# Attention on one core: one maximum-pass tile behind each transposed score tile, diagonal tiles grouped, reciprocals beside the runs of value products

## The chip, the cores and the metric

The program runs on one core of one Trainium2 chip. The time is that of one execution on the device in microseconds, from the first to the last instruction and what lies around them. In a profile, TensorE is PE (and PEld for its weight loads), VectorE DVE, ScalarE ACT, GpSimd POOL and SyncE SP.

## The reference, cut to what matters

```python
xn = layernorm(x)                                  # x: (4, 2048, 512) fp32
q, k, v = xn @ W_q.T, xn @ W_k.T, xn @ W_v.T       # 16 heads of 32 channels
scores = where(causal, q @ k.T, -inf)              # 2048 x 2048 per head
ctx = softmax(scores / sqrt(32)) @ v
attn = ctx @ W_o.T + b_o
# and a gated feed-forward part on the same xn:
r = sigmoid(mix_r @ W_r.T); ffn = r * (relu(mix_k @ W_k.T) ** 2 @ W_v2.T)
out = x + attn + ffn
```

The weights are scaled so that scores are large, so the softmax needs its row maximum, and the products of scores run on pairs of rounded and residual numbers.

## The kernel before

Three stages follow one another: `project_and_ffn` (projections and feed-forward, about the first 1,150 us), `attention` (up to about 3,470 us) and `project_out`. The change touches `attention` alone.

Attention works through 16 groups (4 sequences times 4 groups of 4 heads). In a group, queries come in four blocks j = 0 to 3 of 512. Block j has 4(j+1) steps, one for each 128 keys, 40 steps in a group. In each step TensorE makes one transposed score tile (128 keys by up to 512 queries) for each of the 4 heads (`scores`, line 952; on the diagonal a mask product at 958 follows), ScalarE takes its exponential (815), and TensorE multiplies the probabilities with the values (`weigh`) and with ones for the row sums (`total`), both through line 967. GpSimd first adds the probability tiles of two steps (790), so that one `total` serves a pair. The value products of two steps and the row sums of an earlier pair stand together in one run, in every even step between its second and third transposed tile. I number a run by its step.

The softmax subtracts a row maximum, which must be known before the transposed tiles are made. So there is a second pass ahead of it, the maximum pass. `ENTRY` lists its tiles: for block j, head h, 128 queries r and key block c, a tile of 128 queries by up to 512 keys (`entry`, line 936). Tiles with c < j are full (512 wide); those with c = j are diagonal, 128 to 512 wide, and need a mask. VectorE reduces each to a column of `m_part` (871 for full, 876 for diagonal tiles). After the last tile of a block it reduces to the negated maximum (882); an entry `(j,)` then transposes it to a row (928), VectorE copies it (863), and four DMAs on SP's queue (`store_m`, 705) put it into the spare row of the query stack. The first transposed tile of block j waits for that (`m_ld[j]`, line 947). A group has 160 tiles and 4 transposes. They go through three banks (`mx`), so a tile waits until VectorE has read the one three before it. The transposed tiles have three banks of their own (`sT`).

The pass runs `AHEAD` entries ahead. `share_out` places the entries in the 40 steps of a group, five pieces a step (around the transposed tiles, with piece 2 behind the run). Before, it does so with a small model: up to three in a piece, often right behind the run. The first 8 steps (`PEEL`) stand outside the loop, whose body holds 80 steps (two groups), so its jump lies at step 8 of every second group.

At the end of a block, ScalarE copies the output (831) and three steps after its end the sums (837); VectorE takes the reciprocal in four parts (898), here in the four steps from the third after the end, behind the step's tiles; GpSimd multiplies (797), seven steps after the end; SP stores the result (`store_o`, 724).

SP's queue runs in program order. For each block of a group: the store of the block before, the four row copies `store_m` (for j = 0 those of block 2 of the same group), a wait for the end of the block's score products, and the loads of queries for the group after next. The last store of a pair of groups stands at the end of the loop's body. GpSimd's order in a step is the pair of tiles in odd steps, then the product of line 797, if one is due.

## Time and profile before

| | us |
|---|---|
| median of 3 runs | 3667.04 (3665.07 to 3668.88) |
| the profiled execution | 3667.66 |
| its span, first to last instruction | 3665.9 |
| TensorE busy | 3540.4 |
| VectorE busy | 2267.7 |
| granted clock, mean of the execution | 0.979 |

The sums below are made against the profiled execution. Times in the rows are microseconds from the start of its span. A matmul's busy time includes its way through the array, so the distance of two starts says more than a duration. An idle stretch is given in brackets with what ended it. The rows of the trace are mostly from group 3, from the run of its step 0 at 1638.48 to that of the next group at 1777.29.

### The profile page before, as it was taken

To read this page: it belongs to the slowest core of one execution; us is meant where nothing else is said; L and a number is where in the kernel's file an instruction comes from. 1 tells how busy PE (TensorE), PEld (TensorE's weight loads), DVE (VectorE), ACT (ScalarE), POOL (GpSimd) and SP (SyncE) were. 2 spreads that over 40 slices of the span, in tenths; PEclk is the share of its full clock that TensorE was granted. 3 is DMA by queue.
4 is the path that set the end of the run, shared out by engine and by line. 5 is a ranking of instruction groups with operands and counts; after the bars stand their busy time and mean duration, and the time that the engine had idled before them with its cause. 6 is when DMAs were issued, how large, how long until landed. Compare 5 with 4: busy or idle time off the path is not lost. (4 is left out here: it accounts for less than half of the span.)

```text
span 3665.9 us, 68037 instructions
## 1 busy us (share of the span) xinstructions
PE 3540.4 (97%) x19536; PEld 2163.0 (59%) x19536; DVE 2267.7 (62%) x4925; ACT 1726.9 (47%) x3368; POOL 1579.1 (43%) x597
## 2 busy tenths in 40 slices
PE   7999999999997999999999999999999999999799
PEld 5887887887885554454445445444444545545377
DVE  6545555554554777677677677677777777677122
ACT  4333333333332455555555555555555555555521
POOL 1112212212113356555555555555555555555543
PEclk9999999999997899999999999999999999999899
DMA  4342342343345431231222322322322312300177
GB/s 152 115 127 82 108 132 85 103 133 88 97 133 105 93 79 47 62 79 45 65 64 50 75 54 52 80 47 52 81 51 55 79 48 62 79 10 10 46 269 256
DMA packets 219876, 315.99 MB, mean 86 GB/s; under 512 B 17632, under 2 KB 84192, under 8 KB 219488
## 3 DMA queue, kind: packets, MB, share of 16 engines
q1 hardware_dynamic: 211040, 294.46, 30.9%
q10 hardware_dynamic: 8448, 16.78, 1.2%
q8 instruction: 192, 3.15, 0.4%
q14 instruction: 196, 1.61, 0.2%
HBM read 176.43 MB, written 134.22 MB: 85 GB/s over the span
## 5 line engine op out<-in xcount | busy, mean ns | idle before, releaser
L815 ACT ACTIVATE probs<-scores_t 128x512 f32<-128x512 f32 (+3 forms) x2560 | 1208.3, 541 | 1028.5 <-PE scores_t L958 511.7
L790 POOL TENSOR_TENSOR probs<-probs 128x2048 f32<-128x2048 f32 (+1 forms) x320 | 1183.2, 3697 | 1039.3 <-PE o_ps L967 970.8
L871 DVE TENSOR_REDUCE m_part<-scores 128x1 f32<-128x512 f32 x1536 | 991.9, 680 | 363.7 <-PE scores L936 360.2
L936 PE MATMUL scores<-k_stack,q_stack 96*128 96x512 f32 (+2 forms) x2560 | 959.7, 431 | 35.0 <-DMA v_group<-v_all 18.9
L952 PE MATMUL scores_t<-q_stack,k_stack 97*128 97x512 f32 (+2 forms) x2560 | 912.8, 399 | 39.2 <-issue 20.6
L936 PEld LDWEIGHTS scores<-k_stack,q_stack 96*128 96x128 f32 x2560 | 462.7, 192 | 512.5 <-issue 214.1
L876 DVE CUSTOM_DVE_ANT_0 junk<-scores,tri 128x128 f32<-128x128 f32 (+3 forms) x1024 | 482.9, 484 | 259.6 <-PE scores L936 253.7
L952 PEld LDWEIGHTS scores_t<-q_stack,k_stack 97*128 97x128 f32 x2560 | 483.5, 192 | 154.2 <-ACT probs L815 84.5
L967 PE MATMUL o_ps<-probs,v_group 128*32 128x512 f32 (+3 forms) x5120 | 550.6, 549 | 0.0
L210 POOL TENSOR_TENSOR x_block<-x_block,bias 128x512 f32<-128x512 f32 x68 | 136.9, 2042 | 624.8 <-DVE xn L328 624.8
L464 PE MATMUL ring<-a_hi,w_hi 128*128 128x512 f32 x768 | 305.6, 398 | 9.6 <-DVE a_lo L368 4.7
L967 PE MATMUL s_ps<-probs,ones 128*32 128x512 f32 (+1 forms) x2560 | 307.0, 551 | 0.4 <-POOL probs L790 0.4
L464 PE MATMUL ring<-a_lo,w_hi 128*128 128x512 f32 x768 | 304.5, 397 | 0.0
L464 PE MATMUL ring<-a_hi,w_lo 128*128 128x512 f32 x768 | 304.4, 396 | 0.0
L967 PEld LDWEIGHTS o_ps<-probs,v_group 128*32 128x32 f32 x5120 | 135.6, 111 | 244.6 <-issue 156.3
L898 DVE RECIPROCAL s_sb<-s_sb 128x128 f32<-128x128 f32 x256 | 239.1, 941 | 57.4 <-ACT s_sb L837 56.0
L958 PE MATMUL scores_t<-tri_b,ident_b 128*128 128x128 bf16 x1024 | 239.3, 234 | 0.0
L264 ACT ACTIVATE st_hi<-ring 128x512 fp32r<-128x512 f32 x128 | 76.4, 600 | 313.6 <-PE ring L464 308.9
L464 PE MATMUL ring<-w_hi,b_hi 128*128 128x512 f32 x512 | 208.3, 407 | 2.0 <-DVE st_lo L355 2.0
L221 POOL TENSOR_TENSOR f_out<-f_out,x_block 128x512 f32<-128x512 f32 x64 | 81.9, 1293 | 297.4 <-DVE f_out L438 297.2
L464 PE MATMUL ring<-w_hi,b_lo 128*128 128x512 f32 x512 | 202.5, 395 | 0.0
L464 PE MATMUL ring<-w_lo,b_hi 128*128 128x512 f32 x512 | 202.3, 395 | 0.0
(87 smaller groups left out, 3330.6 us busy)
## 6 DMA issues: line engine op xcount, KB each, us to landing
q_stack<-q_hi SPq DMA_DIRECT2D x128, 256.0 KB, 4.4
k_stack<-k_hi SPq DMA_DIRECT2D x128, 256.0 KB, 5.7
x_block<-in_x SPq DMA_DIRECT2D x17, 1024.0 KB, 6.9
q_hi<-st_hi SPq DMA_DIRECT2D x64, 256.0 KB, 2.6
q_lo<-st_lo SPq DMA_DIRECT2D x64, 256.0 KB, 3.1
k_hi<-st_hi SPq DMA_DIRECT2D x64, 256.0 KB, 3.3
k_lo<-st_lo SPq DMA_DIRECT2D x64, 256.0 KB, 4.0
v_all<-v_st SPq DMA_DIRECT2D x64, 256.0 KB, 2.6
```

The lines of the kernel that those rows point to most:

```text
L210: nc.gpsimd.tensor_tensor(buf[:, t, :], buf[:, t, :], bias[:], ALU.add).then_inc(res_done, 1)
L221: nc.gpsimd.tensor_tensor(f_out[c % 2][:], f_out[c % 2][:], xb[blk % 2][:, t, :], ALU.add).then_inc(part_done, 1)
L464: last = nc.tensor.matmul(out[:], lhs, rhs, start=(k == 0), stop=(k == len(pairs) - 1))
L790: nc.gpsimd.tensor_tensor(even[:, :, col:], even[:, :, col:], odd[:, :, col:], ALU.add)\
L815: nc.scalar.activation(pr[x % NPR][:, h, col:], sT[bank(x * HG + h, PAIR * HG)][:, col:], ACT.Exp, scale=SCALE).then_inc(ex_done, 1)
L871: nc.vector.tensor_reduce(dst, mx[s][:], AX_X, ALU.max).then_inc(mx_freed, 1)
L876: nc.vector.tensor_tensor_reduce(out=junk[s][:, 0:w], in0=mx[s][:, 0:w], in1=tri[:, BLK - w:BLK], scale=1.0, scalar=MASKED, op0=ALU.add, o ...
L898: nc.vector.reciprocal(sums, sums).then_inc(rc_done, 1)
L936: nc.tensor.matmul(dst[:, 0:w], qs[mpar][0:QK_ROWS, h, q0:q0 + P], ks[mpar][0:QK_ROWS, h, c * BLK:c * BLK + w], start=True, stop=True)\
L952: last = nc.tensor.matmul(dst[:, col:], ks[par][0:QK_ROWS + 1, h, kt * P:(kt + 1) * P], qs[par][0:QK_ROWS + 1, h, j * BLK + col:(j + 1) * ...
L958: last = nc.tensor.matmul(dst[:, d:d + P], ident_b[:], tri_b[:], start=False, stop=True, skip_group_check=True)
L967: last = nc.tensor.matmul(dst[h * HD:(h + 1) * HD, col:], lhs[h], pr[x % NPR][:, h, col:], start=(kt == 0), stop=(kt >= STEPS[j] - (1 if d ...
```

## The change

The order of the maximum pass is written out instead of computed. `share_out` now gives one tile to each of pieces 0, 1, 3 and 4 of every step (behind each transposed tile) and none to piece 2; a transpose of a maximum rides along with a tile. In `ENTRY`, the diagonal tiles of a block stand together, ordered by width, and for blocks 2 and 3 they are put in after 26 full tiles, so that they fall beside the diagonal steps of the transposed tiles. `AHEAD` goes from 84 to 92, the transpose of a block's maximum comes 9 tiles into the next block and not 6, `PEEL` goes from 8 to 12. The four reciprocals of a block stand 5, 7, 8 and 9 steps after its end, between the second and the third tile of the step, and GpSimd's product stands 10 steps after it and not 7. Nothing is computed otherwise than before, and no instruction is added.

```diff
--- before.py
+++ after.py
@@ -524,65 +524,36 @@
     NX = 3
 
 
-    ENTRY = []
+    ENTRY, FIRST_OF, LAST_OF = [], [], []
     for j in range(NB):
-        chunks = [(j, h, r, c) for h in range(HG) for r in range(TT) for c in range(j + 1)]
-        ENTRY += chunks[:2 * NX] + ([(j - 1,)] if j else []) + chunks[2 * NX:]
+        full = [(j, h, r, c) for h in range(HG) for r in range(TT) for c in range(j)]
+        cut = [0, 0, 26, 26][j]
+        chunks = full[:cut] + [(j, h, r, j) for r in range(TT) for h in range(HG)] + full[cut:]
+        FIRST_OF.append(chunks[0])
+        LAST_OF.append(chunks[-1])
+        ENTRY += chunks[:3 * NX] + ([(j - 1,)] if j else []) + chunks[3 * NX:]
     ENTRY.append((NB - 1,))
     NENT = len(ENTRY)
 
     TAKEN = [sum(len(x) > 1 for x in ENTRY[:e + 1]) for e in range(NENT)]
     NTAKE = TAKEN[-1]
-    AHEAD = 84
+    AHEAD = 92
     ROWS_AHEAD = sum(len(x) == 1 for x in ENTRY[:AHEAD])
 
+    INVERT_AT = (5, 7, 8, 9)
+
     def share_out():
 
 
-
-        LATENCY = 250
-        pieces = []
+        out, begun = [], AHEAD
         for n in range(NSTEP):
-            j = max(j for j in range(NB) if S0[j] <= n)
-            r = n - S0[j] - j * TT
-            w = BLK - max(r, 0) * P
-            qk = (max(w, 2 * P) + (P if r >= 0 else 0)) / 2.4 + 50
-            invert = 870 if 2 <= n - S0[j] <= TT + 1 else 0
-            pieces += [(qk, invert), (qk, 0), (3 * (4 * w / 2.4 + 70) if n % 2 == 0 else 0, 0), (qk, 0), (qk, 0)]
-        entries = ENTRY[AHEAD:] + ENTRY[:AHEAD]
-
-        def cost(x):
-            return 200 if len(x) == 1 else 30 + (BLK if x[3] < x[0] else (x[2] + 1) * P) / 0.96
-
-        def place(rate, slack):
-            out, begun, now, dve, spare, freed, neg = [], 0, 0, 0, 0, [0] * NX, 0
-            for own, invert in pieces:
-                now += own
-                dve = max(dve, now) + invert if invert else dve
-                spare += own * rate - invert
+            for piece in range(5):
                 first = begun
-                while begun < NENT and spare >= 0:
-                    x = entries[begun]
-                    ready = max(freed[-NX] + LATENCY / 2, neg + LATENCY / 2 if len(x) == 1 else 0)
-                    if now + slack < ready:
-                        break
-                    now = max(now, ready)
-                    spare -= cost(x)
-                    mm = P / 2.4 if len(x) == 1 else max(BLK if x[3] < x[0] else (x[2] + 1) * P, 2 * P) / 2.4
-                    now += mm
-                    dve = max(dve, now + LATENCY) + cost(x)
-                    freed.append(dve)
-                    if x[1:] == (HG - 1, TT - 1, x[0]):
-                        neg = dve = dve + 330
+                if piece != 2:
                     begun += 1
-                out.append((AHEAD + first, AHEAD + begun))
-            return out
-
-        for slack in range(0, 1000, 50):
-            for percent in range(50, 125):
-                out = place(percent / 100, slack)
-                if out[-1][1] >= AHEAD + NENT:
-                    return out
+                    while len(ENTRY[begun % NENT]) == 1:
+                        begun += 1
+                out.append((first, begun))
         return out
 
     SHARE = share_out()
@@ -603,7 +574,7 @@
 
 
 
-    PEEL = 8
+    PEEL = 12
     NPAIRS = NG // 2
     PAIR = 2 * NSTEP
 
@@ -789,7 +760,7 @@
                         even, odd = pr[(x - 1) % NPR], pr[x % NPR]
                         nc.gpsimd.tensor_tensor(even[:, :, col:], even[:, :, col:], odd[:, :, col:], ALU.add)\
                             .then_inc(pair_done, 1)
-                    u = unit_ended(x - 7, last)
+                    u = unit_ended(x - 10, last)
                     if u is not None:
 
                         pool.wait_ge(rc_done, (g0 * NB + u + 1) * TT)
@@ -863,7 +834,7 @@
                         nc.vector.tensor_copy(m_row[j % 2][:], mx[s][0:HG * TT, 0:P]).then_inc(row_done, 1)
                         return
                     j, h, r, c = ENTRY[e]
-                    if (h, r, c) == (0, 0, 0) and not (first and j == 0):
+                    if ENTRY[e] == FIRST_OF[j] and not (first and j == 0):
 
                         dve.wait_ge(neg_done, mg * NB + j)
                     dst = m_part[:, h * TT + r, c:c + 1]
@@ -876,7 +847,7 @@
                         nc.vector.tensor_tensor_reduce(
                             out=junk[s][:, 0:w], in0=mx[s][:, 0:w], in1=tri[:, BLK - w:BLK], scale=1.0,
                             scalar=MASKED, op0=ALU.add, op1=ALU.max, accum_out=dst).then_inc(mx_freed, 1)
-                    if (h, r, c) == (HG - 1, TT - 1, j):
+                    if ENTRY[e] == LAST_OF[j]:
 
                         dve.wait_ge(mx_freed, mg * NTAKE + TAKEN[e])
                         nc.vector.tensor_reduce(m_neg[j % 2][:], m_part[:, :, 0:j + 1], AX_X, ALU.max,
@@ -886,16 +857,18 @@
                     take(0, 0, e, first=True)
 
                 def at(g0, x, last, peeled=False):
-                    for piece in entries_of(x, last, peeled):
-                        for over, e in piece:
-                            take(g0, over, e, first=peeled)
+                    entries = entries_of(x, last, peeled)
+                    for over, e in entries[0] + entries[1]:
+                        take(g0, over, e, first=peeled)
                     for piece in range(TT):
 
-                        u = unit_ended(x - 3 - piece, last)
+                        u = unit_ended(x - INVERT_AT[piece], last)
                         if u is not None:
                             dve.wait_ge(s_cp, g0 * NB + u + 1)
                             sums = s_sb[u % 2][:, piece * P:(piece + 1) * P]
                             nc.vector.reciprocal(sums, sums).then_inc(rc_done, 1)
+                    for over, e in entries[2] + entries[3] + entries[4]:
+                        take(g0, over, e, first=peeled)
 
                 for x in range(PEEL):
                     at(0, x, False, peeled=True)
@@ -928,7 +901,7 @@
                         nc.tensor.transpose(dst[0:HG * TT, 0:P], m_neg[j % 2][:], ident[:]).then_inc(mm_done, 1)
                         return
                     j, h, r, c = ENTRY[e]
-                    if (h, r, c) == (0, 0, 0):
+                    if ENTRY[e] == FIRST_OF[j]:
                         pe.wait_ge(kv_ld[mpar][j], (i + over // 2 + 1) * 64)
                         pe.wait_ge(q_ld[mpar][j], (i + over // 2 + 1) * 48)
                     w = BLK if c < j else max((r + 1) * P, 2 * P)
```

## Rows read from the trace of the kernel before

**Rows 1.** The page, section 1: busy us (share of the span), instructions of TensorE.
```profile
PE 3540.4 (97%) x19536; PEld 2163.0 (59%) x19536; DVE 2267.7 (62%) x4925; ACT 1726.9 (47%) x3368; POOL 1579.1 (43%) x597
```

**Rows 2.** Waits of the whole span: engine, line, releaser, us in total, times, longest.
```profile
PEld scores L936 <- DVE m_part L871: 180.7, 467, 1.6
```

**Rows 3.** Windows: length, busy (instructions) of PE, PEld, DVE, ACT, POOL; clock, DMA share, GB/s.
```profile
1638.48:1777.29 138.81, 137.34 (x869) 69.13 (x869) 101.57 (x249) 79.30 (x169) 78.98 (x24) 1.00 0.28 62
1777.29:1921.62 144.33, 138.94 (x869) 69.65 (x868) 101.26 (x249) 79.35 (x169) 78.89 (x24) 0.98 0.27 60
```

**Rows 4.** The same view for line 967 alone: length, PE, PEld, clock, DMA share, GB/s.
```profile
1638.48:1777.29 138.81, 48.81 (x480) 13.37 (x481) 1.00 0.28 62
```

**Rows 5.** TensorE's timeline: start, us, engine, line, operation, names, shapes, count.
```profile
1676.90 0.63 PE L952 MATMUL scores_t<-q_stack,k_stack 97*128 97x512 f32 x2
1677.37 0.40 PE L936 MATMUL scores<-k_stack,q_stack 96*128 96x512 f32 x1
...
1678.37 1.04 PE L967 MATMUL s_ps<-probs,ones 128*32 128x512 f32 x8
1679.34 0.98 PE L936 MATMUL scores<-k_stack,q_stack 96*128 96x512 f32 x3
1680.16 0.62 PE L952 MATMUL scores_t<-q_stack,k_stack 97*128 97x512 f32 x2
1680.75 0.50 PE L936 MATMUL scores<-k_stack,q_stack 96*128 96x512 f32 x1
```

**Rows 6.** VectorE's timeline in the same score part.
```profile
1680.61 1.88 DVE L871 TENSOR_REDUCE m_part<-scores 128x1 f32<-128x512 f32 x3
1682.41 0.28 DVE L876 CUSTOM_DVE_ANT_0 junk<-scores,tri 128x128 f32<-128x128 f32 x1
```

**Rows 7.** Timeline where VectorE was idle when its tile was issued.
```profile
1752.88 0.80 PE L936 MATMUL scores<-k_stack,q_stack 96*128 96x512 f32 x3
...
1753.32 0.69 DVE L871 TENSOR_REDUCE m_part<-scores 128x1 f32<-128x512 f32 x1 [0.18 <-PE scores L936]
```

**Rows 8.** VectorE's timeline: the negated maximum; a reciprocal and the tile behind it.
```profile
1709.69 0.22 DVE L882 TENSOR_REDUCE m_neg<-m_part 128x16 f32<-128x64 f32 x1
...
1662.28 0.94 DVE L898 RECIPROCAL s_sb<-s_sb 128x128 f32<-128x128 f32 x1
1663.13 1.22 DVE L871 TENSOR_REDUCE m_part<-scores 128x1 f32<-128x512 f32 x2
```

**Rows 9.** TensorE's timeline: a narrow diagonal tile, a transposed tile, its mask.
```profile
1767.68 0.36 PE L936 MATMUL scores<-k_stack,q_stack 96*128 96x256 f32 x1
1767.88 0.34 PE L952 MATMUL scores_t<-q_stack,k_stack 97*128 97x384 f32 x1
1768.06 0.23 PE L958 MATMUL scores_t<-tri_b,ident_b 128*128 128x128 bf16 x1
```

**Rows 10.** The timeline of SP's DMA issues at step 6.
```profile
1664.37 0.38 SPq L724 DMA_DIRECT2D ctx_t<-o_norm  x1
1664.90 2.46 SPq L705 DMA_DIRECT2D q_stack<-m_row  x4
```

**Rows 11.** TensorE's timeline: the run of step 10.
```profile
1671.15 1.39 PE L967 MATMUL o_ps<-probs,v_group 128*32 128x512 f32 x12
```

**Rows 12.** GpSimd's timeline at steps 9 and 10.
```profile
1672.32 3.47 POOL L790 TENSOR_TENSOR probs<-probs 128x1536 f32<-128x1536 f32 x1 [2.32 <-PE o_ps L967]
1675.76 1.29 POOL L797 TENSOR_TENSOR o_norm<-o_sb,s_sb 128x512 f32<-128x512 f32 x1
```

**Rows 13.** The DMA view of 1667.9 to 1668.3: busy tenths in 40 slices.
```profile
DMA  0000050000010202020000000000000000000000
```

**Rows 14.** The loop's jump: TensorE's timeline, then windows (length, busy engines, clock, DMA).
```profile
1522.45 0.79 PE L952 MATMUL scores_t<-q_stack,k_stack 97*128 97x512 f32 x1 [3.46 <-issue]
...
1519.00:1522.40 3.40, 0.00 (x0) 0.00 (x0) 2.57 (x5) 0.91 (x2) 0.91 (x1) 0.69 0.27 87
1522.50:1527.00 4.50, 4.50 (x20) 1.54 (x24) 0.00 (x0) 1.19 (x2) 0.98 (x1) 0.50 0.36 88
```

## The prediction

> **What bounds the kernel now.** I read the page first. TensorE is busy for 97% of the span [rows 1]. The waits then say where it stops: its weight loads for a maximum-pass tile (line 936) wait 180.7 us for VectorE to free a bank (line 871) [rows 2], though VectorE is busy for only 101.6 of the 138.8 us of a group [rows 3]. The two hold each other up through three banks. TensorE's busy time hides this, since a product that ran early covers the wait for the next.
>
> So I cut the attention stage into its natural periods. One pass over a group of four heads takes 138.8 us in the odd groups and 144.3 us in the even ones [rows 3]. Within a group the work repeats every two steps: a run of value products and row sums (line 967), then a score part with eight transposed score tiles and the maximum-pass tiles. The runs are busy 48.8 us of a group [rows 4]. The end of each of the 20 runs overlaps the next product by 0.07 us (a run ends at 1678.37 + 1.04 = 1679.41, the next product starts at 1679.34) [rows 5], so the runs take 47.4 us and the score parts 138.8 - 47.4 = 91.4 us. The change leaves the runs as they are. It can only shorten or lengthen score parts, and it moves one thing beside them: the normalisation on GpSimd.
>
> **The score part when every tile is full.** The change gives most score parts eight full tiles, one behind each transposed tile. I count from the part's first product. That product holds TensorE 0.34 us and the following ones 0.24 (three start-to-start in 0.82) [rows 5], so the first maximum tile is issued at 0.34. VectorE starts on it 0.44 later [rows 7], at 0.78, and takes 0.60 per full tile (three from 1680.61 to 1682.41) [rows 6]. It frees tiles at 1.38, 1.98, 2.58, 3.18 and 3.78. A tile that has to wait is issued 0.14 after the release (1680.61 to 1680.75) [rows 5, 6]. TensorE alone would manage a pair every 0.47. Tile 8 needs tile 5's bank and goes at 3.92, and the run begins 0.33 after it (1677.37 to 1677.70) or up to 0.1 later when it had to wait [rows 5]. Score part: **4.3 us**, bound by VectorE, which then idles through most of the run.
>
> **The other score parts of the new order**, by the same reckoning from this base:
> - Steps 4, 12, 14, 24, 26, 32, 34 (named by their run): 4.3 each, 30.1 together (the diagonal tiles in some are full width or come last).
> - Steps 0, 28: the last tile of a block is followed by the negated maximum on VectorE and its wait, about 0.38 more (0.22 for the operation [rows 8] and an estimated 0.16 for the two waits around it); with the masks in step 0, 4.9 and 4.7.
> - Step 2: one row transpose more, a cast of some 0.25: 4.6. Step 38: 4.2.
> - Steps 6, 10 and 30 hold a reciprocal in the middle (those at steps 7, 11 and 31). It holds VectorE 0.85 (1662.28 to 1663.13) [rows 8]: 5.15, 5.0, and 5.4 with the row transpose. The other reciprocals stand beside a run, where VectorE has over 1.5 us free, and cost nothing; without that cover each would cost 0.85.
> - Steps 8 and 36: diagonal tiles beside diagonal tiles. VectorE is quick there (0.28 us busy for the narrowest [rows 6]) and TensorE sets the pace, at 0.42 for a narrow tile, a transposed tile and its mask (1767.68 to 1767.88 to 1768.06 and 0.04 to the next) [rows 9]: 3.65 each. Steps 18, 20, 22, likewise with wider tiles, a reciprocal or a maximum in them: 4.0, 4.35, 3.9.
> - Step 16: the row transpose of the last block follows that block's last full tile directly, so TensorE waits for VectorE (tile 4 is done at 3.18, the maximum at about 3.6) and starts the remaining four tiles only then: 5.55.
>
> The sum is 30.1 + 4.9 + 4.7 + 4.6 + 4.2 + 5.15 + 5.0 + 5.4 + 7.3 + 12.25 + 5.55 = 89.2 us, against 91.4. **The even spread gains 2.3 us a group**, as the same 164 tiles need VectorE either way and the slow full tiles are now next to each other. A slip of 0.1 in each part would be 2, so I keep 0.3 to 4.3. Over groups 1 to 14: -32 us (-4 to -60). In group 0 the twelve peeled steps now hold 101 tiles and not 89, all paced by VectorE, some +2, and its remaining steps gain 3.5; the last group loses about what it gains. Ends together: -1.
>
> **What is moved, and what is queued behind it.** The product of output and reciprocal (line 797) goes from seven steps after the end of a block to ten. A group's last block ends at step 39, so it was done at step 6 of the next group and is now at step 9. Step 9 is odd, and there GpSimd first adds its pair of probability tiles, which waits for the run of step 10. SP's queue stores this result (line 724) and only behind that issues the four row copies of block 2 (line 705), which step 12's first score product waits for (line 947, with everything behind it on TensorE). Before, the store was issued at 1664.37 and the copies from 1664.90 [rows 10], and they had landed nearly nine microseconds before the need. After, the trace itself shows the place it moves to: the run of step 10 starts at 1671.15 [rows 11], the pair is added from 1672.32, and the product that follows it runs from 1675.76 to 1677.05 [rows 12]; it is now block 0's, and will be the previous group's. Then, by the distances on SP: store at 1677.24, first copy 0.53 later, the fourth 1.9 after that (four issues in 2.46) [rows 10], at 1679.7. Its packets are last seen at 1668.08, 1.3 us after its issue at about 1666.8 [rows 13]. The row is there at **1681.0**. In the new order the first product of step 12 would be due at 1671.15 + 2.5 (run) + 2.95 (six tiles, up to the seventh transposed one) = 1676.6, near the 1676.9 of before [rows 5]. TensorE stands still for 4.4 us. Of the landing no row gives an end by itself; between 0 and 2.5 us the stall is 3.1 to 5.6, and I take 4.4.
>
> The idle time has a second price. At the loop's jump TensorE is idle 3.46 us; the granted clock falls to 0.69 on average in it and is 0.50 (1.2 GHz) in the 4.5 us after [rows 14]. The even groups are 144.3 - 138.8 = 5.5 us longer for an idle stretch of 3.6, so the clock costs 1.9. A stall of 4.4 will bring the same: restart 0.9 slower, the short run of step 12 1.4 slower, less 0.8 for the reciprocal at step 11, which the stall now covers: 4.4 + 0.9 + 1.4 - 0.8. **Per group 5.9 us** (4.0 without the clock, 7.2 with the late landing).
>
> Fifteen groups have it (not group 0). In nine (the odd ones and 14) it is new: 9 x 5.9 = +53. In the six with the loop's jump, which the change moves from step 8 to step 12 (PEEL 12), fetch and stall run side by side. SP's own jump adds 0.4, so they cost 6.4 where the jump cost 5.5: 6 x 0.9 = +5.
>
> The Trainium skill, "DMA: Bandwidth & Descriptors", section "Anatomy of one DMA", gives a DMA a fixed cost of about 2.0 us, measured on another issuing path. By it the stall would be 0.7 longer, an estimate of 15 x 0.7 = 10 us on top; the packets of the row copies speak for 1.3.
>
> **Sum.** The profiled execution took 3667.66 us (span 3665.9; the median of the runs is 3667.04). 3667.7 - 32 - 1 + 53 + 5 = **3692.7 us**, slower by 0.7%.
>
> **Rivals.**
> - *The rows are in time* (it ends faster): if the row copies did not stand behind the store, or the product on GpSimd ran before the pair of step 9, no stall would form, and 3667.7 - 33 = 3635. The turning point is the row's landing before 1676.6, 4.4 us earlier than I reckon. The queues run in program order in every group seen here, against it. 0.10.
> - *The spread gains as much as the stall costs*: if the full score part came out at 4.1 and the mixed ones shorter too, some 6 us a group, 3640 + 25 = about 3665. The pace of 0.60 on VectorE speaks against it. 0.12.
> - *The spread gains nothing*: the full tiles side by side are slower than reckoned, or further stretches at the lower clock follow the stall. 3725 to 3740. 0.10.
> - *The clock holds through the stall*: 9 x 1.9 less, 3675; within the range. All jumps here speak against it.
>
> **Chances.** The forecast, 3675 to 3720, has 0.68. A measurement of this kernel can tell about 0.2% (7 us) from no change. Faster by more: 0.10 and a third of the second rival, 0.14. Within: 0.10. Slower: 0.76. The range that leaves out the first rival and half of the third runs from 3656 to 3722.
>
> **What would show it.** The chain: TensorE waiting for the row copy before step 12's first score product, some 4 us, 15 times; SP's store of the output directly ahead of it, and GpSimd's product behind the pair of 1536 columns. The clock at 0.5 behind it. Score parts of 4.3 us with VectorE back to back, and 5.5 at step 16. If the wait on the row copies is absent, the forecast is wrong from that step on; if the score parts of full tiles are under 4.0 or over 4.6, the first term is.

## The result, and the profile after

The changed kernel takes 3739.06 us (median of four, 3736.40 to 3747.15) against 3666.19 (3665.07 to 3668.88): a ratio of **1.0201** (95% interval 1.0184 to 1.0219), slower by 73 us. The prediction was 3692.7 with a range to 3722. The sign and the stall are as predicted; the time lies beyond the range. The profiled execution took 3747.15 us with a span of 3745.4; it is the slowest of the four, 8 us above their median.

The page, section 1, busy times of the engines (the view of [rows 1], now after the change; "answers" means this throughout):

```profile
PE 3521.7 (94%) x19536; PEld 2173.7 (58%) x19536; DVE 2294.6 (61%) x4925; ACT 1738.3 (46%) x3368; POOL 1579.6 (42%) x597
```

TensorE is 19 us less busy in a span 80 us longer, so the new time is idle time of TensorE. The waits of the whole span, first TensorE's own, then its weight loads' (answers [rows 2]):

```profile
PE scores_t L925 <- DMA q_stack<-m_row: 82.6, 16, 6.4
PE scores L901 <- DVE m_neg L853: 23.0, 16, 1.5
PE scores L909 <- DVE m_part L842: 22.0, 47, 0.7
...
PEld scores L909 <- DVE m_part L842: 131.9, 418, 1.1
```

The first row is the predicted stall: line 925 is the score product, `m_row` the row copies. Fifteen of its 16 waits, 77 us, stand at step 12; the other, 5.6 us, is the first product of the stage, which waits about as long before the change (5.0). The weight loads wait less for VectorE than before (131.9 for 180.7), as the even spread was meant to bring. The second row is a wait of 1.4 us at step 17 of every group; the third holds waits of 0.5 us at step 8 and 0.7 at step 32, again in nearly every group.

The windows of groups 3 and 4 (answers [rows 3]):

```profile
1656.01:1802.35 146.34, 137.00 (x870) 69.94 (x869) 103.75 (x251) 79.97 (x169) 78.92 (x24) 0.97 0.27 60
1802.35:1949.19 146.84, 136.84 (x866) 70.44 (x865) 101.84 (x245) 79.72 (x168) 78.96 (x24) 0.95 0.25 58
```

The two windows are each one group, from the run of its step 0 to that of the next. From ScalarE's first exponential of one group to that of the next, which is how the groups are counted from here on, the odd groups take 144.2 us on average (138.9 before), the even ones from 2 to 12 146.9 (144.4 before). The clock is below 1.00 in both kinds now; before it was only in the even ones.

The stall of group 3. TensorE's timeline (answers [rows 5, 11]):

```profile
1689.11 1.71 PE L940 MATMUL o_ps<-probs,v_group 128*32 128x512 f32 x16
...
1694.17 0.49 PE L909 MATMUL scores<-k_stack,q_stack 96*128 96x512 f32 x1
1699.36 0.79 PE L925 MATMUL scores_t<-q_stack,k_stack 97*128 97x512 f32 x1 [4.71 <-DMA q_stack<-m_row]
```

GpSimd's and SP's timelines there, SP's again in group 4 (the even kind), and the DMA view of 1697.5 to 1699.6 (answers [rows 10, 12, 13]):

```profile
1690.29 3.48 POOL L761 TENSOR_TENSOR probs<-probs 128x1536 f32<-128x1536 f32 x1 [1.83 <-PE o_ps L940]
1693.72 1.29 POOL L768 TENSOR_TENSOR o_norm<-o_sb,s_sb 128x512 f32<-128x512 f32 x1
...
1695.21 0.38 SPq L695 DMA_DIRECT2D ctx_t<-o_norm  x1
1695.74 2.46 SPq L676 DMA_DIRECT2D q_stack<-m_row  x4
...
1841.54 0.38 SPq L695 DMA_DIRECT2D ctx_t<-o_norm  x1
1842.44 3.08 SPq L676 DMA_DIRECT2D q_stack<-m_row  x4
```
```profile
DMA  0010000000000010000000000010000000000094
```

Pair, product, store, four row copies, then TensorE: the chain of the prediction, link by link. The fourth copy's packets stand in the 27th slice of 0.0525 us, at 1698.9, 1.3 us after its issue at about 1697.6; TensorE starts 0.5 later. In group 4 the jump of the loop falls into it: the copies start 0.90 after the store and not 0.53, and take 3.08 us to issue and not 2.46. There the wait is 6.44:

```profile
1847.59 0.79 PE L925 MATMUL scores_t<-q_stack,k_stack 97*128 97x512 f32 x1 [6.44 <-DMA q_stack<-m_row]
```

The granted clock around that stall (windows: length, busy of PE, PEld, DVE, ACT, POOL, clock, DMA, GB/s):

```profile
1694.65:1699.36 4.71, 0.01 (x1) 0.00 (x1) 2.09 (x7) 0.02 (x1) 0.36 (x1) 0.78 0.16 57
1699.36:1704.41 5.05, 5.05 (x29) 2.21 (x29) 2.24 (x3) 1.79 (x3) 1.27 (x1) 0.53 0.73 156
1704.41:1708.69 4.28, 4.28 (x20) 2.65 (x17) 3.56 (x6) 3.80 (x8) 0.00 (x0) 1.00 0.00 0
```

As at the loop's jump of before [rows 14], the five microseconds behind the idle time run near 1.2 GHz (0.53), and then 2.4 GHz comes back. I call this a low stretch. But TensorE also meets this behind much shorter waits. Its timeline at step 17 of the same group, where the clock held, and at step 32, where it fell:

```profile
1721.59 0.28 PE L901 MATMUL scores<-ident,m_neg 128*16 128x128 f32 x1 [1.44 <-DVE m_neg L853]
...
1771.44 0.50 PE L909 MATMUL scores<-k_stack,q_stack 96*128 96x512 f32 x1 [0.67 <-DVE m_part L842]
...
1772.35 3.62 PE L940 MATMUL o_ps<-probs,v_group 128*32 128x512 f32 x16
```

A run of 16 products takes 1.92 us at full clock and 3.62 in the last row. Such a second low stretch follows the wait of step 17 or of step 32 in seven of groups 1 to 14 (3, 4, 6, 8, 9, 11 and 14).

VectorE's timeline in the score parts of full tiles (answers [rows 6]); then, in a fence each, the window of group 0 after and before:

```profile
1705.13 4.87 DVE L842 TENSOR_REDUCE m_part<-scores 128x1 f32<-128x512 f32 x8 [2.10 <-PE scores L909]
```
```profile
1186.20:1365.80 179.60, 172.93 (x889) 86.16 (x888) 127.86 (x310) 81.16 (x167) 76.33 (x22) 0.85 0.37 77
```
```profile
1186.60:1354.60 168.00, 164.18 (x881) 84.11 (x882) 122.79 (x305) 80.19 (x167) 76.40 (x22) 0.88 0.40 83
```

Eight full tiles in 4.87 us, 0.61 each; these parts take 4.34 us as forecast (4.3). Group 0 is 11.6 us longer by these windows, at a granted clock of 0.85 and not 0.88.

### The profile page after: what moved, and what is told of

It reads as the page before. It is cut to its first block and busy times, and to the rows that moved or that the text cites. A ratio compares the mean times of both kernels' runs of the same rounds, so it can differ in the third digit from the quotient of the medians.

```text
span 3745.4 us, 68035 instructions
## 1 busy us (share of the span) xinstructions
PE 3521.7 (94%) x19536; PEld 2173.7 (58%) x19536; DVE 2294.6 (61%) x4925; ACT 1738.3 (46%) x3368; POOL 1579.6 (42%) x597
## 5 line engine op out<-in xcount | busy, mean ns | idle before, releaser
L842 DVE TENSOR_REDUCE m_part<-scores 128x1 f32<-128x512 f32 x1536 | 948.9, 681 | 370.9 <-PE scores L909 368.4
L909 PE MATMUL scores<-k_stack,q_stack 96*128 96x512 f32 (+2 forms) x2560 | 1086.8, 428 | 57.9 <-DVE m_part L842 22.0
L925 PE MATMUL scores_t<-q_stack,k_stack 97*128 97x512 f32 (+2 forms) x2560 | 1011.5, 398 | 86.8 <-DMA q_stack<-m_row 82.6
L925 PEld LDWEIGHTS scores_t<-q_stack,k_stack 97*128 97x128 f32 x2560 | 494.3, 193 | 428.0 <-issue 324.0
L847 DVE CUSTOM_DVE_ANT_0 junk<-scores,tri 128x128 f32<-128x128 f32 (+3 forms) x1024 | 465.4, 487 | 306.6 <-PE scores L909 294.8
L909 PEld LDWEIGHTS scores<-k_stack,q_stack 96*128 96x128 f32 x2560 | 507.1, 199 | 245.2 <-DVE m_part L842 131.9
L940 PE MATMUL o_ps<-probs,v_group 128*32 128x512 f32 (+3 forms) x5120 | 559.8, 557 | 0.0
L210 POOL TENSOR_TENSOR x_block<-x_block,bias 128x512 f32<-128x512 f32 x68 | 137.3, 2048 | 626.9 <-DVE xn L328 626.9
L940 PE MATMUL s_ps<-probs,ones 128*32 128x512 f32 (+1 forms) x2560 | 318.7, 570 | 0.4 <-POOL probs L761 0.4
L940 PEld LDWEIGHTS o_ps<-probs,v_group 128*32 128x32 f32 x5120 | 138.4, 113 | 258.8 <-issue 138.8
```

Source lines behind the costliest of these rows:

```text
L210: nc.gpsimd.tensor_tensor(buf[:, t, :], buf[:, t, :], bias[:], ALU.add).then_inc(res_done, 1)
L842: nc.vector.tensor_reduce(dst, mx[s][:], AX_X, ALU.max).then_inc(mx_freed, 1)
L847: nc.vector.tensor_tensor_reduce(out=junk[s][:, 0:w], in0=mx[s][:, 0:w], in1=tri[:, BLK - w:BLK], scale=1.0, scalar=MASKED, op0=ALU.add, o ...
L909: nc.tensor.matmul(dst[:, 0:w], qs[mpar][0:QK_ROWS, h, q0:q0 + P], ks[mpar][0:QK_ROWS, h, c * BLK:c * BLK + w], start=True, stop=True)\
L925: last = nc.tensor.matmul(dst[:, col:], ks[par][0:QK_ROWS + 1, h, kt * P:(kt + 1) * P], qs[par][0:QK_ROWS + 1, h, j * BLK + col:(j + 1) * ...
L940: last = nc.tensor.matmul(dst[h * HD:(h + 1) * HD, col:], lhs[h], pr[x % NPR][:, h, col:], start=(kt == 0), stop=(kt >= STEPS[j] - (1 if d ...
```

## The experiments

Each is timed against the kernel before on the same chip (medians 3667.4 to 3669.4). "Theory A" and "theory B" are those of the text ahead of each result.

**e1: the product one step earlier in the changed kernel.** The reciprocals of a step are taken in reverse with it, so that the oldest comes first.

```
-                    u = unit_ended(x - 10, last)
+                    u = unit_ended(x - 9, last)
-                    for piece in range(TT):
+                    for piece in reversed(range(TT)):
```

> The changed kernel with GpSimd's product 9 steps after the end of a block and not 10, so that a group's last one stands in step 8 (even), ahead of the pair of step 9. At step 8 the reciprocal of the older block is taken before that of the younger, so that the product's count holds. Theory A (the changed kernel is slow because TensorE waits at step 12 for the row copies queued behind the store): the 15 waits on the row copies in groups 1 to 15 vanish, an odd group falls from 143.3 us by about 6 to 137, the even ones keep the loop's jump and fall by 1 to 2, and the time is 3739 - 9 x 6 - 6 x 1.5 = about 3676. Theory B (the even spread of the tiles itself is slow, and the wait only uses time that VectorE needs anyway): the time stays over 3720 and another wait takes the place.

Measured: 3705.11 us (3692.84 to 3706.44), ratio 1.0091 (1.0072 to 1.0110). 34 us back, where A had 63; neither theory's time. The waits of the run:

```profile
PE scores_t L925 <- issue: 37.5, 6, 6.4
...
PE scores L901 <- DVE m_neg L853: 22.9, 16, 1.5
```

The wait on the row copies is gone from the loop; odd groups fall from 144.2 to 138.8, but the even ones stay at 147.4. Two things took its place: low stretches of the clock now stand behind the waits at steps 17 and 32 (nine of groups 1 to 14 have one; in the changed kernel seven), and the loop's jump, 6 times, costs 6.25 us of idle time where it cost 3.4 in the kernel before.

**e2: the four row copies ahead of the store in SP's queue, in the odd groups.**

```
-                            if u >= 1:
+                            if u >= 1 and u != NB:
                                 store_o(g0, u - 1)
...
+                                if u == NB:
+                                    store_o(g0, u - 1)
```

> The changed kernel with one swap on SP's queue, in odd groups only: the row copies of block 2 are issued before the store of the group's predecessor and not behind it. Even groups keep the order. Theory A: in the odd groups (8 of them) the wait at step 12 vanishes and each falls from about 143.3 to 137 us, even groups stay at 146 to 148; 3739 - 8 x 6 = about 3691. Theory B: odd and even groups stay as they are, within 2 us each.

Measured: 3704.74 us (3691.87 to 3712.73), ratio 1.0097 (1.0070 to 1.0124). Theory A had 3691.

```profile
PE scores_t L927 <- DMA q_stack<-m_row: 46.0, 8, 6.2
```

Of the 16 waits on the row copies these are left: the first of the stage, the six over the jump and that of group 14. None is in an odd group; these take 139.1 or 140.8 us, the even ones 145.6 to 147.9, much as in the changed kernel. That the store's place in the queue makes the stall is thereby shown without touching GpSimd. The gain is 14 us short of A's: every odd group now has a low stretch behind step 17 (139.1 us), and three of them have one behind step 32 too (140.8).

**e3 and e4: the late product alone, in the kernel before.** e4 moves only the jump; e3 moves the product as well.

```
-    PEEL = 8
+    PEEL = 12
```
```
-                    u = unit_ended(x - 7, last)
+                    u = unit_ended(x - 10, last)
```

> The kernel before, with its own order of tiles and its own reciprocals, but GpSimd's product 10 steps after the end of a block and 12 steps outside the loop. Theory A: the same wait on the row copies appears at step 12 in groups 1 to 15, 4 to 6 us each with the lower clock behind it, and the time rises by 9 x 6 + 6 x 1 = about 60 to 3726. Theory B: the late product costs nothing without the even spread, under 3680.

> The kernel before with 12 and not 8 steps outside the loop, and nothing else. It prices the place of the loop's jump and the first group's schedule. Theory A: the jump costs 5.5 us wherever it stands, and the time is within 5 us of the kernel before. Theory B (the loop's new place is what makes the first and the even groups of the changed kernel longer): 3685 or more, with even groups over 147 us.

Measured: e4 3671.28 us (3669.02 to 3674.93), ratio 1.0011 (1.0002 to 1.0021): the place of the jump alone costs next to nothing (4 us). e3 3748.57 us (3746.98 to 3749.11), ratio 1.0219 (1.0202 to 1.0236): 77 us over e4 for the product alone, more than the whole change (A had 3726). The windows of group 3 in e3, then in e4:

```profile
1645.70:1791.50 145.80, 139.42 (x869) 69.78 (x869) 101.48 (x248) 79.23 (x169) 78.89 (x24) 0.98 0.26 59
```
```profile
1639.60:1778.90 139.30, 137.25 (x869) 69.15 (x869) 101.38 (x248) 79.21 (x169) 78.88 (x24) 1.00 0.27 62
```

The odd groups are 7.0 us longer on average (146.3 and 139.3), with 4.3 us idle in each (34.3 us over eight). The even groups, where the stall lies over the jump, are 2.7 longer.

**e5: the new spread alone**, with the reciprocals, the product and the jump where they were.

```
-    PEEL = 12
+    PEEL = 8
-                    u = unit_ended(x - 10, last)
+                    u = unit_ended(x - 7, last)
-                        u = unit_ended(x - INVERT_AT[piece], last)
+                        u = unit_ended(x - 3 - piece, last)
```

The reciprocals also follow all tiles of a step again.

> The new order and placing of the tiles alone: reciprocals 3 to 6 steps after the end of a block behind all tiles of the step, GpSimd's product at 7, 8 steps outside the loop, all as before. No wait on the row copies is expected. Theory A (VectorE's 0.60 us per tile sets the score parts, so a reciprocal of 0.85 us in one is paid in full): about 11 more reciprocals stand in parts of full tiles than in e1_mul9, +9 us a group, less the 3 us that the loop's jump was longer there: 3705 + 14 x 9 - 6 x 3 = about 3810. Theory B (the even spread has slack for the reciprocals): within 15 us of 3705.

Measured: 3771.60 us (3770.09 to 3773.79), ratio 1.0278 (1.0261 to 1.0295), slower than the whole change although no row copy is late. The waits:

```profile
PE scores L907 <- DVE m_part L842: 47.0, 94, 0.9
PE scores L899 <- DVE m_neg L853: 35.7, 16, 2.3
```

Theory A is nearer, and too high by 38 us. With eight full tiles in a score part VectorE has no slack in it, and each reciprocal that falls there is paid for; the new spread needs the new places of the reciprocals.

**e6: the new places of the reciprocals alone**, in the kernel before, with the product at nine and the jump at twelve. As in e1 they stand between the second and the third tile of a step, the oldest first.

```
-                        u = unit_ended(x - 3 - piece, last)
+                        u = unit_ended(x - (5, 7, 8, 9)[piece], last)
```

> The old order and placing of the tiles, with the new places of the reciprocals (5, 7, 8 and 9 steps after the end, between second and third tile), GpSimd's product at 9 and 12 steps outside the loop. Against the kernel before with 12 steps outside the loop (3671.3). Theory A: 12 of 16 reciprocals leave the score parts for the runs, but the old placing had left room for them, so a group gains 0 to 3 us, while the loop's jump, which now meets SP's query loads at step 12, costs 3 us more in six groups: 3640 to 3690. Theory B (the reciprocals beside the runs are where a gain of the whole change would lie): under 3640.

Measured: 3673.29 us (3669.88 to 3675.89), ratio 1.0008 (0.9998 to 1.0017), 2 us from e4 and within theory A. The odd groups gain 0.9 us each and the even ones lose 1.8, as their jump is idle for 36.3 us over six here too. The old spread has little use for the new places.

**e7: 18 more products ahead of the wait of step 12, in the odd groups.** Their result is overwritten; they only keep TensorE at work while it would wait. The wait for a free bank (`ex_done`) moves ahead of them and of the wait on the row copies.

```
...
+                    if kt == 0 and h == 0 and j == 2 and over == 1:
+                        for _ in range(18):
+                            nc.tensor.matmul(dst[:], ks[par][0:QK_ROWS, h, 0:P],
+                                             qs[par][0:QK_ROWS, h, j * BLK:(j + 1) * BLK], start=True, stop=True)
...
```

> The changed kernel with 18 products of 512 columns (3.9 us at full clock) issued in the odd groups into the free bank just ahead of the wait on the row copies at step 12, so that TensorE works through most of the 4.7 us in which it stood idle. Their result is overwritten; nothing of the computation changes. Theory A (the lower clock behind the stall is a price of its own, 2 us): the stall ends at the same time, the clock stays at 1.0 behind it, and an odd group falls by about 2 us of its 143.3, unless the clock then falls at the next wait, in step 17, which would return 1.5. 3739 - 8 x 2 = 3723, with the second fall 3735. Theory B (the clock costs nothing, as VectorE sets the pace behind the stall): within 4 us of 3739.

Measured: 3734.64 us (3732.20 to 3735.71), ratio 1.0177 (1.0161 to 1.0192). The timeline of group 3:

```profile
1688.95 4.28 PE L924 MATMUL scores_t<-q_stack,k_stack 96*128 96x512 f32 x18
1693.74 0.50 PE L929 MATMUL scores_t<-q_stack,k_stack 97*128 97x512 f32 x1 [0.51 <-DMA q_stack<-m_row]
...
1694.88 0.86 PE L944 MATMUL o_ps<-probs,v_group 128*32 128x256 f32 x16
```

The windows of groups 3 and 5:

```profile
1649.50:1794.10 144.60, 140.46 (x886) 72.53 (x886) 103.22 (x249) 80.08 (x169) 78.96 (x24) 0.98 0.25 60
1939.40:2082.30 142.90, 138.70 (x886) 72.14 (x886) 103.21 (x249) 79.91 (x169) 78.96 (x24) 0.99 0.26 60
```

The time is theory A's for a second fall of the clock (3735). Behind the filled wait the clock stays up: a product takes 0.50 us and not 0.79, a run's 16 products 0.86 and not 1.51. Yet an odd group takes 144.3 us on average, as in the changed kernel (144.2). The clock falls later instead: behind step 17 in all seven, and behind step 32 in six of them. The one without the second fall takes 142.9. What is gained stands where no filler is: between the two traces 7 us in group 0 (172.7 for 179.6) and 6 in the even groups.

**e8: e1 with the last maximum row of block 3 four pieces later**; the four tiles that it had kept back follow two by two.

```
+        none, two = ((17, 3), (17, 4), (18, 0), (18, 1)), ((18, 3), (18, 4), (19, 0), (19, 1))
...
-                if piece != 2:
-                    begun += 1
+                tiles = 0 if piece == 2 or (n, piece) in none else 2 if (n, piece) in two else 1
...
```

> As e1_mul9, and the row transpose of block 3 no longer directly behind that block's last full tile: four pieces later (behind the third transposed tile of step 18), with the four narrow tiles of block 0 that would stand there made two by two after it. Theory A (TensorE waits 1.4 us there in every group, and the clock sometimes falls behind it): the wait on the negated maximum goes, 1.1 us a group and the low clock at step 17, 3705 - 15 x 1.1 - 8 = about 3680. Theory B (VectorE is the bound, another tile waits instead): 3700 or more.

Measured: 3673.94 us (3666.42 to 3681.30), ratio 1.0018 (1.0008 to 1.0028), 31 us under e1 (A had 3680). The wait on `m_neg` is gone, no low stretch is left at step 17, and odd groups take 137.6 on average. The 1.43 us of each such wait are not what was paid. The first window is group 5 of e1, its one odd group without a low stretch, and the second, in a fence of its own, group 5 of e8:

```profile
1940.10:2077.50 137.40, 133.07 (x868) 68.51 (x868) 103.05 (x249) 79.92 (x168) 78.99 (x24) 1.00 0.28 63
```
```profile
1930.60:2067.70 137.10, 133.91 (x868) 68.80 (x868) 102.97 (x249) 80.36 (x168) 79.03 (x24) 1.00 0.28 63
```

With the clock up, the wait's end is worth 0.3 us. The six odd groups of e1 with a low stretch take 139.1, 1.6 more each; e8 has two such groups (behind step 32). So in the odd groups 6.6 of the 8.7 us gained are clock. Of the rest between the traces, group 0 has 8 and the last group 6.6.

**e9: e1 with the jump at step 16**, away from SP's query loads.

```
-    PEEL = 12
+    PEEL = 16
```

> As e1_mul9 with 16 steps outside the loop, so that its jump lies at step 16. Theory A (the jump at step 12 takes 6.3 us in place of 3.4 because the fetch of instructions stands behind SP's loads of queries, issued a microsecond earlier): the jump is 3.4 to 3.8 us again, -17, and the first group a few us shorter, as its 16 peeled steps hold fewer tiles each: about 3683. Theory B (the new loop body is slower to fetch wherever it jumps): 3700 or more, with TensorE idle over 6 us at step 16.

Measured: 3684.60 us (3681.42 to 3690.48), ratio 1.0047 (1.0031 to 1.0064), 20 us under e1, as theory A had it (3683), but only in part for A's reason. Between the traces, 25 us apart, the six even groups with the jump give 8.4 (147.4 to 146.0 on average), as new waits of 0.7 and 0.5 us at steps 12 and 2 take back some of the 3 us of idle time saved in each. The odd groups give 9.2: from group 3 on none of them has a low stretch, though their waits at steps 17 and 32 are as long as in e1. Group 0 gives 8. The jump of group 4 in four kernels, each with SP's last query load (SPq) and TensorE's first product behind the jump (PE). First e1:

```profile
1833.09 0.89 SPq L658 DMA_DIRECT2D q_stack<-q_hi  x2
1834.18 0.32 SPq L658 DMA_DIRECT2D q_stack<-q_lo  x1
...
1840.55 0.79 PE L925 MATMUL scores_t<-q_stack,k_stack 97*128 97x512 f32 x1 [6.27 <-issue]
```

e4:

```profile
1810.38 0.32 SPq L687 DMA_DIRECT2D q_stack<-q_lo  x1
...
1821.62 1.22 PE L952 MATMUL scores_t<-q_stack,k_stack 97*128 97x512 f32 x2 [3.39 <-issue]
```

e6:

```profile
1814.49 0.32 SPq L687 DMA_DIRECT2D q_stack<-q_lo  x1
...
1820.96 1.22 PE L954 MATMUL scores_t<-q_stack,k_stack 97*128 97x512 f32 x2 [5.67 <-issue]
```

e9:

```profile
1822.53 0.32 SPq L658 DMA_DIRECT2D q_stack<-q_lo  x1
...
1839.40 0.50 PE L925 MATMUL scores_t<-q_stack,k_stack 97*128 97x512 f32 x1 [3.30 <-issue]
```

TensorE jumps where its idle time starts: at 1834.3, 1818.2, 1815.3 and 1836.1. Where that is within a microsecond of the last query load's issue (e1, e6) it stands still for 5.7 to 6.3 us; where the load is 8 or 14 us old (e4, e9), for 3.3 to 3.4.

**e10 and e11: what is left when the waits are taken away.** e10 is e8 with `PEEL = 16`, so the jump at step 16; e11 also takes two reciprocals each at steps five and seven behind a block's end, which puts them all beside a run.

```
-    INVERT_AT = (5, 7, 8, 9)
+    INVERT_AT = (5, 5, 7, 7)
```

> Both repairs on top of e1_mul9: the row transpose of block 3 four pieces later, and 16 steps outside the loop. Theory A (what was left of the loss was the wait behind block 3 and the long jump, and they are independent): 3705 - 31 - 20 = 3654, faster than the kernel before by 0.4%, with groups of 137 us (odd) and 142 to 144 (even). Theory B (the gains overlap, since each only moves the place where the clock falls): 3665 to 3675.

> As e10_row_peel16, with the reciprocals two by two at 5 and 7 steps after the end of a block, so that all stand in even steps beside a run. Theory A (a reciprocal in a score part costs its 0.85 us, and two fit beside a long run): the parts of steps 6, 10 and 30 lose 0.7 to 0.85 each, steps 4 and 28 gain up to 0.6 in return as their runs are too short or the pair too long: 0.5 to 2 us less a group, 8 to 30 us in all. Theory B (two in a row hold VectorE past the run): no gain or slower by up to 1 us a group.

Measured: e10 3662.03 us (3656.36 to 3668.96), ratio 0.9981 (0.9972 to 0.9990), between its two theories. e11 **3615.02 us** (3612.61 to 3615.41), ratio 0.9851 (0.9836 to 0.9866), 1.5% under the kernel before, and 47 us under e10 where theory A had 8 to 30. The window of group 3 in e10, and in the next fence those of groups 3 and 4 in e11:

```profile
1638.60:1775.50 136.90, 133.65 (x868) 68.47 (x867) 102.75 (x249) 80.36 (x169) 79.04 (x24) 1.00 0.28 63
```
```profile
1627.20:1761.60 134.40, 133.31 (x869) 68.31 (x867) 102.73 (x249) 80.46 (x169) 78.98 (x24) 1.00 0.28 64
1761.60:1903.00 141.40, 135.62 (x869) 68.98 (x870) 102.71 (x249) 80.45 (x168) 78.91 (x24) 0.99 0.26 61
```

The score parts of steps 6, 10, 18 and 30 shorten by 0.71, 0.69, 0.47 and 0.80 us: the reciprocals that had stood in the middle of them, one in each part, for the 0.85 us that [rows 8] has for one. That is 2.7 us a group, 43 us over 16. The even groups gain more (145.6 to 141.8 on average): in e10 three of them had a low stretch at step 32, in e11 none has.

**e12: e11 with the product at ten again**, to price the stall where nothing else stands near it.

> The e11 kernel (3615.0) with GpSimd's product ten steps after the end of a block again, and nothing else. It asks what the late product costs in the new order of the tiles when neither the loop's jump nor a wait behind block 3 stands close to it. Theory A: the late product costs the same in both orders, and its removal from the changed kernel brought back only 34 us because the jump and two other waits took its place. Then TensorE waits for the row copies in 15 groups, 4.5 to 5 us each, with the clock at half behind each wait, and the time is 3615 + 77 = 3692 (3680 to 3705), the 77 from e3 less e4. Theory B: in the new order the wait really costs only what its removal brought back: 3615 + 34 = 3649.

Measured: 3720.67 us (3719.59 to 3722.12), ratio 1.0140 (1.0123 to 1.0157), 106 us over e11: both theories are too low, A by 29 us and B by 72. TensorE's timeline at the stall of group 3:

```profile
1685.88 0.79 PE L929 MATMUL scores_t<-q_stack,k_stack 97*128 97x512 f32 x1 [4.59 <-DMA q_stack<-m_row]
...
1687.87 1.51 PE L944 MATMUL o_ps<-probs,v_group 128*32 128x256 f32 x16
```

The windows of groups 3 and 4:

```profile
1642.30:1783.70 141.40, 135.76 (x869) 69.33 (x867) 102.88 (x249) 80.44 (x168) 78.95 (x24) 0.98 0.26 61
1783.70:1932.50 148.80, 138.09 (x869) 69.82 (x870) 103.01 (x249) 80.68 (x168) 78.88 (x24) 0.97 0.25 58
```

An odd group is 7.0 us longer (141.4 for 134.4), all of it within one period of two steps: score part 5.4, of which 4.6 idle, the short run behind it 1.5, the next score part 0.2. The even groups, whose jump is now four steps away, pay 7.6 on average (149.4 for 141.8).

## Why the prediction was wrong, by its own steps

Measured from trace to trace, the change cost 79.5 us of span where the sum had 25. Each side is one execution, and that of the changed kernel is the slowest of its four, so some 6 us of the 79.5 are beyond what the medians have. The chain held. What failed are three terms: the price of the even groups ("so they cost 6.4"), the ends ("Ends together: -1"), and in the odd groups the spread's gain with low stretches of the clock that the sum put at nothing. By groups:

| groups | predicted | measured |
|---|---|---|
| 0 | -1.5 | +11.7 |
| 1 to 13, odd (7) | 7 x (5.9 - 2.3) = +25.2 | +37.2 |
| 2 to 12, even (6) | 6 x (0.9 - 2.3) = -8.4 | +15.2 |
| 14 | 5.9 - 2.3 = +3.6 | +9.2 |
| 15 | +5.9 | +4.3 |
| outside | 0 | +1.9 |

- **The stall: right in place, chain and count; the size right in the odd groups.** The first product of step 12 was due 5.5 us after the run of step 10 began and was (5.54). The row was reckoned 9.85 us after it and TensorE went on at 10.25, so the wait is 4.7 and not 4.4. In four odd groups it is the only low stretch; they take 143.1 to 143.3, which is 5.9 over the 137.3 of e9's odd groups. e12 gives 7.0 where no reciprocal is covered (I had 4.4 + 0.9 + 1.4 = 6.7). The even groups' jump, from which I took the price of the clock, is idle for 3.4 us on average and not 3.6.
- **The landing.** The Trainium skill, "DMA: Bandwidth & Descriptors", section "Anatomy of one DMA", has about 2.0 us fixed for a DMA that GpSimd issues; by it the stall here would have been 5.1, an estimate. From the fourth copy's issue to TensorE's start the trace has 1.76 us, between that and my 1.3.
- **The spread's gain: the term was too large.** With the clock up and no stall (e9), an odd group takes 137.3 against 138.8: 1.5, not 2.3. The full tiles were right (4.34 for 4.3), and so, within 0.15, were most others; but steps 2 (4.83 for 4.6), 20 (4.61 for 4.35), 24 (4.50 for 4.3), 30 (5.62 for 5.4) and 38 (4.38 for 4.2) were each longer. 0.8 x 7 = 5.6 of the 12.0 missed in the odd groups.
- **"TensorE waits for VectorE" at step 16: seen, and its price missed.** I wrote 5.55 for that part; it took 5.40. That the clock would fall behind a wait of 1.4 us, or of 0.7 at step 32, I put only into a rival ("further stretches at the lower clock follow the stall"). Groups 3, 9 and 11 have one and take 145.3 to 145.8: about 2.2 more each, 6.7 us. The time came out at the upper end of that rival, but its mechanism holds only a part of the miss.
- **The even groups: "so they cost 6.4" failed.** The stall over the jump is 5.8 us on average and up to 6.4, where 4.4 + 0.4 = 4.8 was reckoned: the row copies take longer to issue (3.08 for 2.46) and land later while both engines jump. Besides, the even groups now begin with a wait that the odd ones lack: 7.2 us of idle time over seven at step 0. By the code, three banks don't divide the 328 tiles of two groups, so two tiles in a row want the same bank there; no run tried it. I had nothing for it. Group 4:

```profile
1801.32 0.50 PE L909 MATMUL scores<-k_stack,q_stack 96*128 96x512 f32 x1 [1.03 <-DVE m_part L847]
```

Three of the six also have a further low stretch (4, 6 and 8). With the smaller gain of the spread this is 1.0 + 1.0 + 0.8 us in each and 2.2 in three, which makes up the 23.6 us missed, the largest part. Group 14 has the same wait and a low stretch too.
- **"Ends together: -1": wrong in group 0**, by 13. Twelve peeled steps with 101 tiles took 79.2 us, and 12 steps of before 68.9; I had 2 for it. Not the jump's place: e4 has group 0 at 168.3. VectorE is busy 58.5 us in these twelve steps and was 52.4, but its work alone doesn't make the group long. In every kernel with the new order it is busy for 127 to 128 us in group 0, whether the group takes 179.60 us, as in the changed kernel, or 164.90, as in e11:

```profile
1187.10:1352.00 164.90, 161.09 (x889) 81.49 (x890) 127.41 (x310) 82.15 (x167) 76.43 (x22) 0.93 0.42 84
```

The length goes with the granted clock: 180 to 181 us at 0.84 or 0.85 (the changed kernel, e1, e5), 173 at 0.89 or 0.90 (e2, e7, e8, e9), 165 to 167 at 0.93 (e10 to e12). e2 changes nothing in this group and has 172.9, so about 7 of the 11.7 us come and go without an edit to it. Why the clock is lower in some is open.

Of the 73 us by the medians, the late product is worth 34 when it is taken away from this kernel (e1), but 77 to 106 when it is put into one that has nothing else in its place (e3, e12). The waits that are left inherit the slow clock and the collision at the jump. With the waits removed and the reciprocals in pairs, the new spread runs in 3615. No run has these pairs in the old order, so how much of that gain is the spread's isn't shown.

## What to carry to other kernels

Before you move an operation of a side engine, follow its result to the queue that stores it and read what else stands behind that store; here one step of delay on GpSimd held up four 2 KB copies, and TensorE with them. Price a wait of TensorE with what follows it: here 4.6 us idle cost 7.0 (e12), while waits of 1.4 us, taken away, gave back 0.3 each where the clock had stayed up (e8), and a low stretch behind a short wait cost 1.6 to 2.2. And don't add up such waits one by one: taking one away hands part of its price to the next, and the largest gain came last (34 us in e1; 31 and 20 alone and 43 together in e8, e9 and e10; then 47 in e11).

## What the runs showed of the hardware

- After a wait of only 1.44 or 0.67 us the granted clock fell to 1.2 GHz in some groups (a run of 1.92 us took 3.62), and in other groups not. In e7, where it had been kept up behind the long wait, it fell behind the wait of step 17 in all seven odd groups from 1 to 13 and behind that of step 32 in six; in the changed kernel, where the long wait already had a low stretch, it fell behind one of the two in three of the seven. In e9 it fell behind step 17 in group 1, in none of the odd groups from 3 to 13 and in all even ones from 2 to 14, with the same wait in each.
- TensorE's jump back in the loop costs 3.0 to 3.9 us of idle time in the 42 cases where SP's last query load is 7.8 to 29 us old (the kernel before, e4, e5 and e9 to e12), but 5.6 to 6.4 in the 18 where SP has issued 768 KB of loads and the last of them less than a microsecond before (e1, e6, e8). That the fetch of instructions stands behind these loads in the DMA queues is the likely reason; no run moved the loads alone.
- A 2 KB copy from one buffer to another in SBUF, issued by SP: 1.3 us from issue to its last packet, and 0.5 more until TensorE's waiting product starts.
